# A hybrid two-layer transformer kernel: projections of the narrow heads take the next rows first, output tiles are divided up front, and the first latent query products move beside the last rotation

## What was changed

Four parts, each in one stage, with the same arithmetic on the same data.

1. Between the latent stages: the two products of pair 0 are made in `latent_projections` by TensorE straight from `g.wq`, into two PSUM banks `g.ps_first` that both blocks now share, ahead of the transposes of the last tile's rotated queries. `latent_heads` no longer loads or makes them. Its first scores wait for one head's rotated rows and for the first half of the query rows; the second head's rotated rows go to GpSimd, and the second half and the remainder of the values come after the first two maxima.
2. `heads_projections`: ScalarE and VectorE split the rows of tile t+1 ahead of staging tile t, and TensorE waits for GpSimd's fills ahead of the first `turn` in place of the first projection.
3. `head_pairs`: in the last pair VectorE makes the remainders of all nine jobs of the second head, and `back(0)` goes ahead of the last `values`.
4. `heads_output`: VectorE divides all eight tiles at the start (`on` has eight buffers in place of two), and the remainder of `w13` goes from VectorE to GpSimd.

The diff, cut to its core (left out: semaphore counts renumbered for the products that moved, and `by_vector` and `low_index` turned from lists into functions of pair and job):

```diff
@@ latent_projections
-        ps_x = b.ps("ps_x", [P, 512])
+        ps_x, ps_w = g.ps_first[:, 0, :], g.ps_first[:, 1, :]
...
-        ps_w = b.ps("ps_w", [P, 512])
...
+            def first_queries():
+
+                pe.wait_ge(qat_kept, 2 * NT)
+                pe.wait_ge(w_evac, 3 * NP)
+                pe.wait_ge(xt_hi, NT)
+                pe.wait_ge(xt_lo, NT)
+                for half in range(2):
+                    cols = slice(half * 512, (half + 1) * 512)
+                    pe.matmul(g.ps_first[:, half, :], g.wq[:, 0, 0:P], g.qat0[:, cols], start=True, stop=False)
+                    pe.matmul(g.ps_first[:, half, :], g.wq[0:QR1, 0, P:2 * P], g.qat1[:, cols], start=False, stop=True)
...
+                if four and not has_next(i - 3):
+                    first_queries()
                 if four:
                     t = i - 3
                     pe.wait_ge(qr_done, t + 1)
@@ latent_heads
-        ps_t = b.ps("ps_t", [P, lt.SLOTS_T, 512])
+        ps_t = g.ps_first
...
-            load(0)
-            sp.wait_ge(turned, lt.AHEAD)
             load(1)
...
+                if first and i == NT // 2:
+                    pe.wait_ge(slot_free, 2)
+                if first and i == NT:
+                    pe.wait_ge(rope_lo, 1)
...
+                if first and u == 0:
+                    pe.wait_ge(v_split, 3)
...
-            for half in range(2):
-                queries(0, half, ps_t[:, half, :], turned)
             pe.wait_ge(g.loaded_const, 16 * g.N_CONST)
-            pe.wait_ge(slot_free, lt.AHEAD)
-            pe.wait_ge(rope_lo, 2)
-            pe.wait_ge(v_split, 3)
+            pe.wait_ge(query_read, 1)
+            pe.wait_ge(slot_free, 1)
...
-            for head in range(2):
-                act.activation(q_h[HALVES[head], 0, head, :], g.qrt[HALVES[head], 0, :], ACT.Copy).then_inc(rope_hi, 1)
+            act.activation(q_h[HALVES[0], 0, 0, :], g.qrt[HALVES[0], 0, :], ACT.Copy).then_inc(q_hi, 1)
             act.wait_ge(g.kvw_scaled, 1)
             for half in range(2):
-                act.wait_ge(turned, half + 1)
                 high(0, 0, half, ps_t[:, half, :], True)
...
-            v.wait_ge(rope_hi, 2)
-            for head in range(2):
-                rows = HALVES[head]
-                v.tensor_tensor(q_l[rows, 0, head, :], g.qrt[rows, 0, :], q_h[rows, 0, head, :].bitcast(F32),
-                                ALU.subtract).then_inc(rope_lo, 1)
-            for half in range(2):
-                low(0, 0, half, ps_t[:, half, :], slot_free)
+            v.wait_ge(q_hi, 1)
+            v.tensor_tensor(q_l[HALVES[0], 0, 0, :], g.qrt[HALVES[0], 0, :], q_h[HALVES[0], 0, 0, :].bitcast(F32),
+                            ALU.subtract).then_inc(query_read, 1)
+            low(0, 0, 0, ps_t[:, 0, :], slot_free)
+            for i in range(2):
+                maximum(0, i)
+            low(0, 0, 1, ps_t[:, 1, :], slot_free)
             v.wait_ge(v_split, 2)
             v.tensor_tensor(v3[:, :, 1, :], g.vext[:, :, 0:KL], v3[:, :, 0, :].bitcast(F32),
                             ALU.subtract).then_inc(v_split, 1)
-            for i in range(2):
-                maximum(0, i)
...
-            pool.wait_ge(rope_lo, 2)
+            for step in (1, 3):
+                rope_rows(0, 0, step, True)
@@ heads_projections, TensorE
             pe.wait_ge(w_lo, 2)
-            pe.wait_ge(filled, 8)
             for t in range(NT):
                 project(t)
                 if t + 1 < NT:
                     rows(t + 1)
+                if t == 1:
+                    pe.wait_ge(filled, 8)
                 if t >= 1:
                     turn(t - 1)
@@ heads_projections, ScalarE
                 act.activation(g.vx[:, :, t, :, 0:HD], values, ACT.Copy).then_inc(v_hi, 1)
+                if t + 1 < NT:
+                    rows(t + 1)
                 act.wait_ge(qk_done, t + 1)
...
                     act.activation(HIGH[a], twice[t % 2][a], ACT.Copy).then_inc(st_hi, 1)
-                if t + 1 < NT:
-                    rows(t + 1)
@@ NarrowJobs, head_pairs
+        self.engines = [by_vector, [v or t >= self.HEAD_JOBS for t, v in enumerate(by_vector)]]
...
+    def last(self, n):
+        return isinstance(n, int) and n == NP - 1
+
+    def by_vector(self, n, t):
+
+        return self.engines[self.last(n)][t]
...
-            for t in range(NJ - nj.LAG, NJ):
+            for t in range(NJ - nj.LAG, NJ - 1):
                 values(NP - 1, t, False)
-            for blk in range(2):
-                back(NP - 1, blk, False)
+            back(NP - 1, 0, False)
+            values(NP - 1, NJ - 1, False)
+            back(NP - 1, 1, False)
@@ heads_output
-        on = b.sb("on", [P, 2, D])
+        on = b.sb("on", [P, NT, D])
...
-            divided(0)
-            divided(1)
+            for t in range(NT):
+                divided(t)
             for t in range(NT):
                 add(t)
-                if t + 2 < NT:
-                    divided(t + 2)
-                w13_low(t)
                 v.wait_ge(y_added, t + 1)
-                if t >= 1:
-                    after.vector_tile(v, t - 1, y_added)
+                if t < NT - 1:
+                    after.vector_tile(v, t, y_added)
...
         def _(pool):
+            for t in range(NT):
+                cols = slice(t * CH, (t + 1) * CH)
+                pool.wait_ge(w13_hi, t + 1)
+                pool.tensor_tensor(g.w13_l[:, :, :, cols], g.w13_raw[:, :, :, cols], g.w13_h[:, :, :, cols].bitcast(F32),
+                                   ALU.subtract).then_inc(w13_lo, 1)
             after.gpsimd_power(pool)
```

More of the change, by code:

```diff
@@ L567, in __init__, with low_index @@
         self.LAST_S = [max(i for i, job in enumerate(self.S_JOBS) if job[0] == u) for u in range(self.NU)]
-        self.by_vector = [t % self.HEAD_JOBS % 3 == 1 for t in range(self.NJ)]
-        self.low_index = [sum(v == self.by_vector[t] for v in self.by_vector[:t]) for t in range(self.NJ)]
-        self.NV = sum(self.by_vector)
+        by_vector = [t % self.HEAD_JOBS % 3 == 1 for t in range(self.NJ)]
+        self.engines = [by_vector, [v or t >= self.HEAD_JOBS for t, v in enumerate(by_vector)]]
+        self.NV = sum(by_vector)
         self.NF = self.NJ - self.NV
         assert self.NF % self.SLOTS_F == 0 and self.NJ % self.SLOTS_T == 0 and self.NJ % self.SLOTS_P == 0
+    def last(self, n):
+        return isinstance(n, int) and n == NP - 1
+    def by_vector(self, n, t):
+        return self.engines[self.last(n)][t]
+    def low_index(self, n, t):
+        of = self.engines[self.last(n)]
+        return sum(v == of[t] for v in of[:t])
     def width(self, piece):
@@ L660, in count, with freed @@
     def count(self, n, job):
-        return self.AHEAD + self.JOBS * n + job + 1
+        return self.JOBS * n + job + 1
+    def freed(self, n, job):
+        return self.AHEAD + self.count(n, job)
     def slot(self, s, job):
@@ L668, in tile_turned, with tile_freed @@
         return self.count(n, self.group_job[last, i, len(self.GROUPS[i]) - 1])
+    def tile_freed(self, n, i, last):
+        return self.AHEAD + self.tile_turned(n, i, last)
     def row(self, u):
@@ L729, in spread @@
             def spread(n, first, last):
-                sp.wait_ge(slot_free, lt.count(n, lt.sums_job[last]))
+                sp.wait_ge(slot_free, lt.freed(n, lt.sums_job[last]))
                 if not first:
@@ L755, in scores @@
                     pe.wait_ge(exp_done, NTL * n + i - 1)
+                if first and i == NT // 2:
+                    pe.wait_ge(slot_free, 2)
+                if first and i == NT:
+                    pe.wait_ge(rope_lo, 1)
                 if i - 6 in lt.QUERIES_AT and not (isinstance(n, int) and n == NP - 1):
-                    pe.wait_ge(query_read, 2 * n + lt.QUERIES_AT.index(i - 6) + 1)
+                    pe.wait_ge(query_read, 2 * n + lt.QUERIES_AT.index(i - 6) + 2)
                 rows = slice(q * P, (q + 1) * P)
@@ L771, in turn @@
                     job = lt.group_job[last, i, j]
-                    pe.wait_ge(slot_free, lt.count(n, job) - lt.SLOTS_T)
+                    pe.wait_ge(slot_free, lt.freed(n, job) - lt.SLOTS_T)
                     for k in range(k0, k1):
@@ L785, in values @@
                 pe.wait_ge(turned_hi, NG * n + lt.g_off[2 * u + 2])
-                pe.wait_ge(slot_free, lt.tile_turned(n, 2 * u + 1, last))
+                pe.wait_ge(slot_free, lt.tile_freed(n, 2 * u + 1, last))
                 if not (first and u < 2):
                     pe.wait_ge(u_kept, NU * n + u - 1)
+                if first and u == 0:
+                    pe.wait_ge(v_split, 3)
                 for k in range(q + 2):
@@ L794, in values, with queries @@
                 mm.then_inc(value_done, 1)
-            def queries(n, half, out, done):
+            def queries(n, half):
                 if half == 0:
-                    pe.wait_ge(wq_loaded, 32 * n + 32)
+                    pe.wait_ge(wq_loaded, 32 * n)
```

(54 more changed lines are left out.)

## The program it belongs to

```python
x = x + L0_attn_a(layernorm(x))   # latent attention: touched
x = x + L0_ffn(layernorm(x)); x = x + L0_attn_b(layernorm(x)); x = x + L0_ffn(layernorm(x))
x = x + L1_attn_a(layernorm(x))   # 16 narrow heads: touched
x = x + L1_ffn(layernorm(x)); x = x + L1_attn_b(layernorm(x)); x = x + L1_ffn(layernorm(x))

def L0_attn_a(h):                 # T = 1024, H = 16, 128 plain + 64 rotated features
    q = rmsnorm(h @ Wq_a, q_norm_w) @ Wq_b          # rank 192
    kv = rmsnorm(h @ Wkv_a, kv_norm_w) @ Wkv_b      # rank 64
    k_rot = rope(h @ Wk_rope)
    q_rot = rope(q_rot)
    p = softmax(mask(qf @ kf.T / sqrt(192)))
    return (p @ v).reshape(T, H * 128) @ Wo

def L1_attn_a(h):                 # 16 heads of 16 features
    q, k, v = split(h @ w_qkv)
    p = softmax(mask(q @ k.T / 4))
    return (p @ v).reshape(T, 256) @ w_out
```

## Where the time went without the edit

| what | value |
|---|---|
| time, median of 3 | 1332.3 us (1328.56 to 1333.15) |
| the profiled execution: its own time, its span | 1325.59 us, 1323.8 us |
| granted TensorE clock, mean of the profile | 0.959 of full speed |
| busy share: PE, DVE, ACT, POOL | 89%, 59%, 53%, 26% |
| latent_projections ends, latent_heads begins | 94.4 us |
| heads_projections | 811.3 to 877.9 us |
| head_pairs ends, heads_output begins | 1092.7 us |
| first high slice of `w13` ready in heads_output | 1099.5 us |
| feed_forward begins | 1118.5 us |

### Profiler output for the unedited kernel

One profiled execution on the slowest core, in us unless ns is written; L12 is line 12 of the kernel. 1 busy time (PEld: TensorE's weight loads), 2 busy tenths in 40 slices (PEclk: granted clock), 3 DMA queues, 4 the chain that ended last, 5 costly groups with the idle time before them and its releaser, 6 DMA issues. The chain is left out here.

```text
span 1323.8 us, 22336 instructions
## 1 busy us (share of the span) xinstructions
PE 1174.2 (89%) x7132; PEld 971.5 (73%) x7132; DVE 787.6 (59%) x1875; ACT 702.5 (53%) x1520; POOL 347.6 (26%) x345
## 2 busy tenths in 40 slices
PE   6978999999998899998989996679999995998798
PEld 3535877777777789997879995557777764886587
DVE  3755877777877455654446654457877845336621
ACT  3536767777776254543335553338888884323122
POOL 2632322123300400000000002006676660432023
PEclk9987999999999989999989997989999998998799
DMA  4200000000000500000000000010010200000000
GB/s 155 72 22 4 20 20 4 21 19 16 20 7 12 164 32 0 0 1 1 0 24 1 0 0 3 0 48 17 17 33 17 80 1 26 1 1 11 1 1 32
DMA packets 13101, 29.93 MB, mean 23 GB/s; under 512 B 2480, under 2 KB 8096, under 8 KB 12384
## 3 DMA queue, kind: packets, MB, share of 16 engines
q1 hardware_dynamic: 11792, 27.96, 7.0%
q10 hardware_dynamic: 1232, 0.98, 0.3%
HBM read 23.36 MB, written 1.11 MB: 18 GB/s over the span
## 5 line engine op out<-in xcount | busy, mean ns | idle before, releaser
L911 DVE TENSOR_REDUCE a_negmax<-a_ps_s 128x1 f32<-128x128 f32 (+7 forms) x128 | 95.9, 749 | 52.3 <-PE a_ps_s L765 51.0
L856 ACT ACTIVATE a_pt_h<-a_ps_t 128x512 fp32r<-128x512 f32 (+1 forms) x192 | 86.4, 486 | 56.5 <-PE a_ps_t L774 56.4
L936 DVE TENSOR_TENSOR a_pt_l<-a_ps_t,a_pt_h 128x512 fp32r<-128x512 f32 (+1 forms) x192 | 100.6, 551 | 19.8 <-ACT a_pt_h L856 17.1
L2143 POOL TENSOR_TENSOR f_w2f_l<-g_space,f_w_l 128x512 fp32r<-128x512 f32 x72 | 92.1, 1291 | 62.1 <-ACT g_space L2019 61.6
L2012 ACT ACTIVATE f_w_l<-c_ps_t 128x512 fp32r<-128x512 f32 x144 | 86.1, 598 | 39.7 <-PE c_ps_t L1944 33.0
L844 ACT ACTIVATE g_space<-a_ps_s,a_negmax 128x128 f32<-128x128 f32 (+7 forms) x128 | 95.2, 744 | 16.9 <-DVE a_negmax L911 14.5
L66 PE MATMUL m_ps_b<-m_w_h,m_xt_h 128*128 128x352 f32 (+1 forms) x288 | 99.8, 346 | 2.1 <-DVE m_xt_l L1274 2.1
L774 PE MATMUL a_ps_t<-g_ident,g_space 128*128 128x128 f32 x576 | 85.4, 275 | 15.9 <-DVE a_pt_l L936 15.9
L67 PE MATMUL m_ps_b<-m_w_l,m_xt_h 128*128 128x352 f32 (+1 forms) x288 | 94.9, 329 | 0.0
L68 PE MATMUL m_ps_b<-m_w_h,m_xt_l 128*128 128x352 f32 (+1 forms) x288 | 94.8, 329 | 0.0
L1252 ACT ACTIVATE m_silu<-m_ps_b 128x176 f32<-128x176 f32 x144 | 44.0, 317 | 91.9 <-PE m_ps_b L68 91.4
(11 more groups left out here) (377 smaller groups left out, 3533.8 us busy)
## 6 DMA issues: line engine op xcount, KB each, us to landing
a_wh<-wh SPq DMA_DIRECT2D x8, 576.0 KB, 3.7
g_space<-a_rows SPq DMA_DIRECT2D x16, 256.0 KB, 3.8
f_w_h<-c_qq SPq DMA_DIRECT2D x14, 256.0 KB, 3.6
g_space<-w SPq DMA_DIRECT2D x8, 397.0 KB, 4.9
c_qq<-w SPq DMA_DIRECT2D x1, 2048.0 KB, 8.5
mr_w_raw<-w SPq DMA_DIRECT2D x1, 1536.0 KB, 9.2
g_X<-x SPq DMA_DIRECT2D x1, 1024.0 KB, 5.5
g_space<-wb SPq DMA_DIRECT2D x1, 1024.0 KB, 4.7
```

The costliest lines, as they stand in the source:

```text
L856: act.activation(pt_h[:, lt.row(u) + k0:lt.row(u) + k1, i % 2 * P:(i % 2 + 1) * P], ps_t[:, lt.slot(s, job), 0:(k1 - k0) * P].rearrange("p ...
L911: v.tensor_reduce(negmax[:, i % lt.SLOTS_P:i % lt.SLOTS_P + 1], ps_s[:, i % 2].rearrange("p a c -> p (a c)")[:, 0:(q + 1) * P], AX, ALU.ma ...
L936: v.tensor_tensor(pt_l[at], ps_t[:, lt.slot(s, job), 0:(k1 - k0) * P].rearrange("p (k c) -> p k c", c=P), pt_h[at].bitcast(F32), ALU.subtr ...
L2143: pool.tensor_tensor(p_l[t % nj.SLOTS_P], p_f[:, nj.low_index[t] % nj.SLOTS_F, :], p_h[t % nj.SLOTS_P].bitcast(F32), ALU.subtract).then_in ...
```

## On the chip

The edit saved 3.5% of the run time.

The changed kernel takes 1285.79 us (median of 4, 1281.85 to 1287.96) beside 1332.72 us for the kernel before: a ratio of 0.9647, 95% interval 0.9623 to 0.9671.

What follows compares the result with a forecast made beforehand. TensorE's waits for other engines' order of work, in four stretches each closed by a barrier, were taken as the bound; 20, 9, 2 and 6 us sum to 37 of 1332.3, giving 1295, taken as 1296; range 1289 to 1306.

Steps and rivals of the forecast that it cites:

- Narrow heads' projections: heads_projections: earlier first projection saves about 5.7 us, rows first save 14 over seven tiles; together about 20 us.
- Latent start: Start of latent_heads: first scores at about 98.8 instead of 108.97 us; some 1.2 us given back, net 9 us.
- The moved products: Before latent_heads: they fill about 4 us in which TensorE waits for the last rotation, so nothing is charged.
- End of the narrow heads: End of head_pairs: VectorE ends the last remainder sooner than GpSimd's 1.27 us, one fold leaves the tail: 2 us.
- Output stage: heads_output: eight remainders on GpSimd take 10.2 us, so the power begins near 1110.5 instead of 1116.72: 6 us.
- the allowance for new waits: Whole kernel: forecast taken as 1296 us where the sum gave 1295, for small new waits.
- The other side: Denser TensorE work lowers the clock from 0.959 by 4%, costing 47 us, ending near 1343; chance of slower 0.02.

Runs made afterwards that it cites:

- the fillers: Kernel before in its old order, with matmuls whose products nobody reads in two of TensorE's waits (narrow heads' projections, output stage): 1327.45 us beside 1333.47, ratio 0.9953.

## Afterwards

### Why the prediction missed on the low side

The main cause of the measured outcome: the change took waits of TensorE for other engines out of four blocks, worth 8.9, 20.2, 0.8 and 6.9 us in a pair of profiles, 37 of the 46.9 us, most of it in the projections of the narrow heads. Some 6 us more are what the old order lost in its usual execution, most likely because TensorE fell to its lower clock behind those waits: with matmuls of no use put into them, and nothing else changed, the old kernel got 6.0 us faster.

- **Narrow heads' projections, forecast 20 us: right, 20.2.** The step was that rows taken ahead of the staging let a projection follow the transposes of the tile before it. The tile went from 6.73 to 4.61 us, and the first projection starts 4.1 us into the block where it started 9.9 us in.
- **Latent start, forecast 9 us net: right, 8.9 to 9.3** in three profiles with the change, beside the first profile of the kernel before. First scores came 4.2 us into the block, before 14.3; about 1 us of that was given back behind the maxima. The moved products were charged nothing, and rightly: from the last rotation's multiply on GpSimd to its end, the block before takes 5.93 us in three profiles with them and 6.25 to 6.74 in five without.
- **End of the narrow heads, forecast 2 us: too much.** The end got 0.8 to 0.9 us shorter: from the start of the last remainder to the end of the block it took 5.1 us before and 4.25 after. The last remainder did get 0.6 us shorter (1.27 to 0.69). The fold that left the tail was worth little: it had run (1089.75 to 1090.77 us) beside ScalarE's copy of the last values (1089.95 to 1090.54), and in its new place it holds the last values back, which start at 1057.18, 0.4 us after their remainder was ready.
- **Output stage, forecast 6 us: right, 6.9.** Eight remainders took 9.88 us on GpSimd where the sum had 10.2; VectorE's last operation ended within 0.1 us of them.
- **The step that failed: the sum of one execution was taken from the median of others, with the old order's loss of clock at nothing.** The 37 us came from the blocks of one profiled execution, 1325.59 us, and were taken from 1332.3; the clock entered only as a risk, that denser work would lower it. That execution was one of the fastest: behind their first stretches the narrow projections and the output stage ran at full clock and took 66.7 and 25.6 us. The same code took up to 69.7 and 30.8 us in executions in which the granted clock fell to 0.82 and 0.66 for stretches, while the new blocks held 46.5 and 18.5 to 18.7 us in three profiles each. With matmuls of no use in TensorE's waits the old kernel took 1327.45 us where it had taken 1333.47 (ratio 0.9953, 0.9941 to 0.9965). So the usual execution most likely lost about 6 us there that the profile did not show, and that was gained as well. Taken from the profiled execution's own time the same sum gives 1288.6 us, 2.8 above what was measured. One more us of the miss is the allowance for new waits, which did not come.
- **The other side, a lower clock from denser work, did not come.** The mean granted clock rose from 0.959 to 0.968 and, in a second profile, 0.972.
- What stays open: 37 and 6 make 43 of the 46 to 47 us measured. The rest is no larger than the intervals (47 us plus or minus 3, the fillers' 6 plus or minus 1.6) allow. How often each old block falls to the lower clock was not measured, since a timed execution shows its time and not its blocks. Neither profile of the unchanged kernel (1325.59 and 1329.85 us) shows the narrow projections or the output stage any longer than 66.7 and 25.6 us; the longer ones come from kernels in which other parts were changed, 30.8 us from the slowest of ten executions. Of the 4.3 us between these two profiles, 2.9 lie in the first stage, where TensorE came to full speed later, and the changed kernel has that scatter too (92.5 and 97.3 us).

### What to carry to other kernels

Before a saving read from one profile is taken from a median, compare the profiled execution's own time with the median: here 1325.59 against 1332.3 said that the profile was of a good execution, and about 6 us could be had from two stages with many short waits, which are those that a reordering will shorten. In an unrolled loop over tiles, see what the next tile's input waits for: ScalarE and VectorE serve in the order written, and moving two short operations ahead of the staging took 2.1 of 6.7 us off every tile.

### What the runs showed of the hardware

A wait of 2.42 us in each tile left TensorE at 2.4 GHz in most tiles and was followed by 1.2 GHz in some, in one execution and not in another of the same code (0.82 and 1.00 over the same 16 us). The Trainium skill says in "TensorE: Matmul & The Clock Gate", section "HAM oscillation — how this bites in real kernels", that in a loop whose groups of matmuls wait for a DMA the wait sends TensorE back to the lower clock, so that the next group starts at half speed; the traces agree in part, here for waits on ScalarE and VectorE and behind some of them only, with 128x256 matmuls of 0.35 us in one tile and 0.55 in the next. Even waits of 0.85 us, between 1.5 us of work, were followed by it in one output stage (1.03 us became 1.91 for the same four matmuls). With 1.19 us of useless matmuls in each 2.42 us wait, and three small ones in each wait of the output stage, the clock stood at 1.00 over these tiles in the profile taken, and the kernel was 0.5% faster.

At the start of the program TensorE's first products ran at half speed for a time that differed between executions of one and the same program: two 128x512 matmuls at 28.2 us took 1.13 us in one profile of the kernel before, and at 28.7 us 2.08 us in the other. In one execution this lasted past 50 us, though the rows show TensorE without a wait from 20 to 52 us, and its first stage took 104.7 us where it took 92.4 to 97.7 in the others.
